# Layernorm outputs of a Mamba-2 macaron block: DMA transposes from SBUF to SBUF in place of matmul transposes

### What does this kernel compute?

```python
x = x + 0.5 * ffn(layernorm(x), W)            # ffn: x @ sign(W).T, W 1024x1024
x = x + attn(layernorm(x), ...)               # the block below
x = x + 0.5 * ffn(layernorm(x), W)

def attn(u):                                  # per core: 2 sequences x 4096 tokens x 1024
    x, z = u @ Wx.T, u @ Wz.T                 # 1024 -> 2048 each
    x = silu(causal_conv4(x))
    b, c = x @ Wb.T, x @ Wc.T                 # 8 heads x 64 states
    dt = softplus(x @ Wdt.T + b_dt)
    y = ssd_scan(x, b, c, dt, -exp(log_a)) + d_param * x
    y = groupnorm(y) * gn_w + gn_b            # over a sequence and a head
    return (y * silu(z)) @ Wout.T
```

### What does the change do?

T1, T2 and T3 become DMA transposes issued by SyncE, from `ut` in SBUF to SBUF; the matmul transposes and the ScalarE copies are gone. T1 writes to `xtm` (free at that time), T2 and T3 to `uF`. A tile of `ut` is free again when its DMA has landed. T steps follow their N steps at once in the order, the first half of N2 and T2 comes two FFN matmul groups earlier, and f and g wait per 128 tokens, not for all 512. The reloads of the Wb and Wc ring move from SyncE's queue to GpSimd's.

```diff
@@ tail_steps(m)
-        out += [("R1", m + 1), ("N1", m + 1, 0), ("N1", m + 1, 1)]
+        out += [("R1", m + 1), ("N1", m + 1, 0), ("T1", m + 1, 0), ("N1", m + 1, 1),
+                ("T1", m + 1, 1)]
     out += [("dt", m), ("c1", m), ("b", m, 0)] + gate[0]
     if nxt:
-        out += [("T1", m + 1, 0), ("N1", m + 1, 2), ("T1", m + 1, 1), ("N1", m + 1, 3)]
+        out += [("N1", m + 1, 2), ("T1", m + 1, 2), ("N1", m + 1, 3), ("T1", m + 1, 3)]
     out += [("c2", m), ("b", m, 1)] + gate[1]
-    if nxt:
-        out += [("T1", m + 1, 2), ("T1", m + 1, 3)]
...
         out.append(("E", m, k // 2, k % 2))
         if nxt and k % 2 == 1:
             out.append(("L2", m + 1, k // 2))
+        if nxt and k == 5:
+            out += [("R2", m + 1, 0), ("N2", m + 1, 0), ("T2", m + 1, 0),
+                    ("N2", m + 1, 1), ("T2", m + 1, 1)]
     if nxt:
-        out.append(("x1st", m + 1))
-    if nxt:
-        out += [("R2", m + 1, 0), ("N2", m + 1, 0), ("N2", m + 1, 1)]
+        out += [("x1st", m + 1), ("R2", m + 1, 1), ("N2", m + 1, 2), ("T2", m + 1, 2),
+                ("N2", m + 1, 3), ("T2", m + 1, 3)]
     out += [("c", m, 0)] + gate[4] + sq[4:5]
-    if nxt:
-        out += [("R2", m + 1, 1), ("T2", m + 1, 0), ("N2", m + 1, 2),
-                ("T2", m + 1, 1), ("N2", m + 1, 3)]
     out += [("c", m, 1)] + gate[5] + sq[5:6]
...
     out += [("c", m, 2)] + gate[6] + sq[6:7]
-    if nxt:
-        out += [("T2", m + 1, 2), ("T2", m + 1, 3)]
-        if m + 2 < NM:
-            out.append(("x0", m + 2))
+    if m + 2 < NM:
+        out.append(("x0", m + 2))
@@ last_steps()
-        out += [("N3", i, 0), ("N3", i, 1)]
+        out += [("N3", i, 0), ("T3", i, 0), ("N3", i, 1), ("T3", i, 1)]
...
             if k == 3:
-                out += [("T3", i, 0), ("N3", i, 2), ("T3", i, 1), ("N3", i, 3)]
-            if k == 5:
-                out += [("T3", i, 2), ("T3", i, 3)]
+                out += [("N3", i, 2), ("T3", i, 2), ("N3", i, 3), ("T3", i, 3)]
@@ sp_prog(e)
+                elif kind in ("T1", "T2", "T3"):
+                    _, m, tt = s
+                    n = NUT[s]
+                    e.wait_ge(sem["u" + kind[1]], 4 * m + tt + 1)
+                    src = ut[:, n % 2 * D:(n % 2 + 1) * D]
+                    if kind == "T1":
...
+                        e.dma_start(
+                            out=xtm[:, tt * D:(tt + 1) * D].rearrange("p (a b) -> p a b", a=KD),
+                            in_=src, transpose=True).then_inc(sem[f"ut{n % 2}"], 16)
+                    else:
...
+                        e.dma_start(
+                            out=cols(uF, KD * CH, tt * 128, KD, CH, 128),
+                            in_=src, transpose=True).then_inc(sem[f"ut{n % 2}"], 16)
@@ pool_prog(e), moved here from sp_prog(e)
+                elif kind in ("b", "c"):
+                    w_ = 8 * s[1] + s[2] + (4 if kind == "c" else 0) + NRING
+                    if w_ < 8 * NM:
+                        e.wait_ge(sem["big"], NBIG[s] + 1)
...
+                        e.dma_start(
+                            out=wr[:, w_ % NRING * INNER:(w_ % NRING + 1) * INNER],
+                            in_=sp_wbc[w_ % 8 * 128:(w_ % 8 + 1) * 128, :]
+                        ).then_inc(sem[f"wb{w_ % NRING}"], 16)
@@ pe_prog(e)
                     if kind == "x" and ot == 0:
-                        e.wait_ge(sem["t2"], 4 * (m + 1))
+                        for tt in (2, 3):
+                            n = NUT[("T2", m, tt)]
+                            e.wait_ge(sem[f"ut{n % 2}"], 16 * (n // 2 + 1))
...
-                    if q == 0:
-                        e.wait_ge(sem["t1" if kind == "f" else "t3"], 4 * (m + 1))
+                    if nh == 0:
+                        n = NUT[("T1" if kind == "f" else "T3", m, tt)]
+                        e.wait_ge(sem[f"ut{n % 2}"], 16 * (n // 2 + 1))
...
-                        mm = e.matmul(pb[:], uF[:, k * CH + tt * 128:k * CH + (tt + 1) * 128],
+                        lo = tt * D + k * 128 if kind == "f" else k * CH + tt * 128
+                        mm = e.matmul(pb[:], (xtm if kind == "f" else uF)[:, lo:lo + 128],
                                       wf[:, k * D + nh * 512:k * D + (nh + 1) * 512],
                                       start=(k == 0), stop=(k == KD - 1))
...
-                elif kind in ("T1", "T2", "T3"):
-                    _, m, tt = s
-                    e.wait_ge(sem["u" + kind[1]], 4 * m + tt + 1)
-                    pt = smallbank(s)[:].bitcast(BF16)
-                    for k in range(KD):
-                        mm = e.transpose(pt[:, k * 128:(k + 1) * 128],
-                                         ut[:, tt % 2 * D + k * 128:tt % 2 * D + (k + 1) * 128],
-                                         ident[:])
-                    mm.then_inc(sem["pc"], 1)
@@ act_prog(e)
-                elif kind in ("T1", "T2", "T3"):
-                    _, m, tt = s
-                    e.wait_ge(sem["pc"], NSMALL[s] + 1)
...
-                    e.activation(
-                        out=cols(uF, KD * CH, tt * 128, KD, CH, 128),
-                        in_=smallbank(s)[:].bitcast(BF16).rearrange("p (a b) -> p a b", a=KD),
-                        func=AF.Copy).then_inc(sem[kind.lower()], 1)
@@ dve_prog(e), N1, N2, N3
-                    if tt >= 2:
-                        e.wait_ge(sem["pc"], NSMALL[("T" + q, m, tt - 2)] + 1)
...
+                    n = NUT[("T" + q, m, tt)]
+                    if n >= 2:
+                        e.wait_ge(sem[f"ut{n % 2}"], 16 * (n // 2))
```

More of the change, by code:

```diff
@@ L157, in first_steps @@
     out = [("L1", 0, tt) for tt in range(NT)]
-    out += [("R1", 0), ("N1", 0, 0), ("N1", 0, 1), ("T1", 0, 0), ("N1", 0, 2),
-            ("T1", 0, 1), ("N1", 0, 3), ("T1", 0, 2), ("T1", 0, 3)]
+    out += [("R1", 0), ("N1", 0, 0), ("T1", 0, 0), ("N1", 0, 1), ("T1", 0, 1),
+            ("N1", 0, 2), ("T1", 0, 2), ("N1", 0, 3), ("T1", 0, 3)]
     for k in range(8):
@@ L163, in first_steps @@
             out.append(("L2", 0, k // 2))
-    out += [("x1st", 0), ("R2", 0, 0), ("R2", 0, 1), ("N2", 0, 0), ("N2", 0, 1),
-            ("T2", 0, 0), ("N2", 0, 2), ("T2", 0, 1), ("N2", 0, 3), ("T2", 0, 2),
-            ("T2", 0, 3)]
+        if k == 5:
+            out += [("R2", 0, 0), ("N2", 0, 0), ("T2", 0, 0), ("N2", 0, 1), ("T2", 0, 1)]
+    out += [("R2", 0, 1), ("N2", 0, 2), ("T2", 0, 2), ("N2", 0, 3), ("T2", 0, 3),
+            ("x1st", 0)]
     return out
@@ L234 @@
 BIG = [s for s in STEPS if s[0] in ("x", "z", "dt", "b", "c", "f", "o", "g")]
-SMALL = [s for s in STEPS if s[0] in ("T1", "T2", "T3", "Bt", "G", "D", "Y", "E", "es",
-                                      "ct", "gn")]
+SMALL = [s for s in STEPS if s[0] in ("Bt", "G", "D", "Y", "E", "es", "ct", "gn")]
+UT = [s for s in STEPS if s[0] in ("T1", "T2", "T3")]
 NBIG = {s: n for n, s in enumerate(BIG)}
 NSMALL = {s: n for n, s in enumerate(SMALL)}
+NUT = {s: n for n, s in enumerate(UT)}
 def bank_free(s):
@@ L259, in bank_free @@
         return "x3", 8 * a[0] + a[1] + 1
-    if kind in ("T1", "T2", "T3"):
-        return kind.lower(), 4 * a[0] + a[1] + 1
     if kind == "ct":
@@ L464, in sp_prog @@
                         e.wait_ge(sem[f"xt{(r - 1) % 2}"], 16 * ((r - 1) // 2 + 1))
+                    if su == 0 and m + 1 < NM:
+                        e.wait_ge(sem["big"], NBIG[("f", m + 1, 7)] + 1)
                     e.dma_start(
@@ L481, in sp_prog @@
                     ).then_inc(sem[f"y_st{j}"], 16)
[L482 to L489, removed]
-                        e.dma_start(
-                            out=wr[:, w_ % NRING * INNER:(w_ % NRING + 1) * INNER],
-                            in_=sp_wbc[w_ % 8 * 128:(w_ % 8 + 1) * 128, :]
-                        ).then_inc(sem[f"wb{w_ % NRING}"], 16)
+                elif kind in ("T1", "T2", "T3"):
[4 more added lines that the diff above has]
+                    if kind == "T1":
+                        if m == 1:
+                            e.wait_ge(sem["big"], NBIG[("f", 0, 2 * tt + 1)] + 1)
+                        elif m > 1:
+                            e.wait_ge(sem["pc"], NSMALL[("Y", m - 2, 2 + tt // 2, 3)] + 1)
+                        e.dma_start(
+                            out=xtm[:, tt * D:(tt + 1) * D].rearrange("p (a b) -> p a b", a=KD),
+                            in_=src, transpose=True).then_inc(sem[f"ut{n % 2}"], 16)
+                    else:
+                        if kind == "T2" and m > 0:
+                            e.wait_ge(sem["big"], NBIG[("z", m - 1, KI - 1)] + 1)
+                        elif kind == "T3" and m == 0:
+                            e.wait_ge(sem["big"], NBIG[("z", NM - 1, KI - 1)] + 1)
+                        elif kind == "T3":
+                            e.wait_ge(sem["big"], NBIG[("g", m - 1, 2 * tt + 1)] + 1)
+                        e.dma_start(
+                            out=cols(uF, KD * CH, tt * 128, KD, CH, 128),
```

(22 more changed lines are left out.)

### What does the profiler show before the change?

The page is one execution under the profiler, slowest core; times in us unless marked ns, Lnnn a source line. Parts: engine busy times, 40 slices in busy tenths (PEclk is TensorE's granted clock), DMA queues, the critical chain, the costliest instruction groups (busy, mean ns, idle before and its releaser), DMA issues.

```text
span 2944.6 us, 54310 instructions; the slowest of 8 cores (2932.2 to 2944.6 us)
## 1 busy us (share of the span) xinstructions
PE 2723.7 (92%) x16264; PEld 1413.1 (48%) x16264; DVE 1993.0 (68%) x3475; ACT 1555.5 (53%) x2814; POOL 394.2 (13%) x850
## 2 busy tenths in 40 slices
PE   1689999999999999989999999999787999999998
PEld 1344554545455454545555454555444444444444
DVE  2447677777767777776867777686556766666664
ACT  1456566565656656555666656566453433443441
POOL 2002121111212111111212111121211000000000
PEclk9899999999999999999999999999888999999999
DMA  9834444443444344344444434443854545445531
GB/s 154 126 99 112 125 119 110 118 112 112 112 126 116 108 123 112 112 101 116 105 125 123 114 101 121 116 105 110 178 152 145 177 153 201 154 155 192 172 110 77
DMA packets 244480, 375.22 MB, mean 127 GB/s; under 512 B 143388, under 2 KB 176228, under 8 KB 234340
## 3 DMA queue, kind: packets, MB, share of 16 engines
q1 hardware_dynamic: 227956, 267.12, 30.7%
q0 software_dynamic: 16240, 104.63, 16.0%
HBM read 224.68 MB, written 155.19 MB: 129 GB/s over the span
## 4 chain that ended last, share of the span: by engine, by line
PE 87%; DMA 4%; DVE 4%; issue 3%; ACT 2%; SPq 0%; DVEq 0%; ACTq 0%
PE pb L676 27%; PE pb L714 15%; PE pb L728 15%; PE pb L701 15%; PE pb L737 3%; PE pb L808 3%; DMA sp_z<-zst 3%; PE pb L812 2%; PE pb L687 2%; PE pb L826 2%; DVE acc L1118 1%; DMA halfc<-half 1%; PE pb L768 1%; PE pb L764 1%; PE pb L789 1%
## 5 line engine op out<-in xcount | busy, mean ns | idle before, releaser
L1118 DVE SCALAR_TENSOR_TENSOR acc<-xp,cwc,acc 128x512 f32<-128x512 bf16 x768 | 571.3, 751 | 165.9 <-ACT acc L903 100.0
L676 PE MATMUL pb<-uF,wz 128*128 128x512 bf16 x2048 | 486.6, 381 | 29.2 <-ACT zst L923 29.1
L676 PE MATMUL pb<-uF,wx 128*128 128x512 bf16 x2048 | 480.4, 382 | 1.5 <-ACT uF L887 1.5
L714 PE MATMUL pb<-wf,uF 128*128 128x512 bf16 x2048 | 467.9, 381 | 3.6 <-ACT uF L887 3.6
L701 PE MATMUL pb<-xc,wr 128*128 128x512 bf16 x2048 | 463.3, 381 | 7.3 <-DMA wr<-sp_wbc 7.3
L887 ACT ACTIVATE uF<-pb 128x1024 bf16<-128x1024 bf16 x192 | 185.2, 1017 | 295.2 <-PE pb L737 294.4
L676 PEld LDWEIGHTS pb<-uF,wz 128*128 128x128 bf16 x2048 | 198.2, 98 | 259.7 <-issue 36.6
L676 PEld LDWEIGHTS pb<-uF,wx 128*128 128x128 bf16 x2048 | 201.5, 98 | 246.7 <-issue 8.4
L701 PEld LDWEIGHTS pb<-xc,wr 128*128 128x128 bf16 x2048 | 198.0, 98 | 233.7 <-issue 12.3
L714 PEld LDWEIGHTS pb<-wf,uF 128*128 128x128 bf16 x2048 | 195.3, 98 | 219.7 <-issue 8.5
L728 PE MATMUL pb<-wz,xc 128*128 128x512 bf16 x1024 | 227.3, 382 | 5.6 <-DVE xc L1301 5.6
(11 more groups left out here) (139 smaller groups left out, 3233.8 us busy)
## 6 DMA issues: line engine op xcount, KB each, us to landing
wr<-sp_wbc SPq DMA_DIRECT2D x125, 512.0 KB, 3.6
sp_xc<-xc SPq DMA_DIRECT2D x64, 512.0 KB, 4.1
sp_z<-zst SPq DMA_DIRECT2D x128, 256.0 KB, 3.0
sp_y<-xc SPq DMA_DIRECT2D x64, 512.0 KB, 5.2
xb<-x POOLq DMA_DIRECT2D x16, 1024.0 KB, 14.0
sp_x<-xb SPq DMA_DIRECT2D x16, 1024.0 KB, 4.0
wx<-sp_y POOLq DMA_DIRECT2D x8, 2048.0 KB, 10.7
wx<-sp_z POOLq DMA_DIRECT2D x8, 2048.0 KB, 12.4
```

What stands on the lines that cost most here:

```text
L676: mm = e.matmul(pb[:], w_[:, lo:lo + 128], uF[:, k * CH:(k + 1) * CH], start=(k == 0), stop=(k == KD - 1))
L714: mm = e.matmul(pb[:], uF[:, k * CH + tt * 128:k * CH + (tt + 1) * 128], wf[:, k * D + nh * 512:k * D + (nh + 1) * 512], start=(k == 0), s ...
L1118: e.scalar_tensor_tensor(out=acc[ot % 2][:], in0=xp[:, lo + k:lo + k + CH], scalar=cw[:, ot * 4 + k:ot * 4 + k + 1], in1=acc[ot % 2][:], o ...
```

### How fast was the old version?

| | before |
|---|---|
| time, median of 3 | 2945.64 us (2945.45 to 2947.96) |
| span of the profiled execution, slowest core | 2944.6 us |
| spans of the 8 cores | 2932.2 to 2944.6 us |
| TensorE busy | 2723.7 us, 92% |
| VectorE, ScalarE, GpSimd busy | 1993.0, 1555.5, 394.2 us |
| ScalarE copies into uF (192) | 185.2 us, 1017 ns each |
| matmul transposes of ut (1536) | 103.6 us |
| hardware DMA queue, software DMA queue | 30.7% and 16.0% of 16 engines' span |

### What was predicted before the run?

Taking the kernel as TensorE-bound outside its first 200 us, the prediction summed 2945.6 - 85 (transposes) + 16 (block stalls) + 3 (last T3) + 18 (start) = 2898 us, range 2866 to 2955 us.

### Faster or slower?

Run time went down by 1.3%.

| | before | after |
|---|---|---|
| time, median | 2945.64 us | 2908.42 us (2901.59 to 2918.93) |
| ratio to before | 1 | 0.9865 (0.9839 to 0.9891) |
| span of the profiled execution, slowest core | 2944.6 us | 2900.0 us |
| TensorE busy | 2723.7 us | 2644.0 us |
| ScalarE busy | 1555.5 us | 1376.1 us |

What follows compares the result with a forecast made beforehand.

Steps and rivals of the forecast that it cites:

- 0.445 us a step, 85 us in all: TensorE's matmul transposes after the first 200 us: 192 token blocks at 0.445 us come off the path, 85 us.
- the 185 us of ScalarE copies: ScalarE's copies of the transposed tiles: off the path, so their removal alone should bring nothing.
- the start: First T1 passes DMA engines saturated with weights from 50 to 75 us, first T2 follows: adds 18 us.
- two rounds: First T1 must pass the weight loads in two rounds, as the ring holds two blocks; within the 18 us added.
- 1 us of stall for each of 16 blocks: T2 DMA transposes nearly fit before the first Wx matmul; 1 us of stall allowed per block, 16 us.
- the tightest place: T2, last first-FFN matmul to first Wx matmul: 14.2 us without transposes, for eviction, statistics, normalisation and two DMA transposes.
- the 6 to 8 that I gave to two of them: Last two T2 DMA transposes before the first Wx matmul: 6 to 8 us, beside x1 store and ring load.
- the last T3: The only T3 without a whole output projection of matmuls ahead of it: adds 3 us.
- moving the Wb and Wc loads to GpSimd's queue: Adds a little latency to loads that have about 7 us; counted as nothing.
- The strongest way to a slower kernel: T2 transposes land near worst case, every block stalls some 8 us: 128 us, time near 3010 us; chance of slower 0.15.

### Why the forecast held, and which terms were off

The main cause of the outcome is TensorE's work: 1536 matmul transposes stood one behind another in the chain of waits of an engine that is the limit from 200 us on. I put that at 0.445 us a step, 85 us in all. With seven eighths of nearly all of them left out of the kernel before, it took 67 us less (54 to 79), where the same figure makes 72; in the trace of the change, the last stage lost 28.3 us of the 28.5 that its 64 steps make, and on three of eight cores fourteen blocks lost 49 to 51 us of 49.8. This step was right. The new order of the steps and the waits per 128 tokens were not run alone; their share in the gain is not shown.

I said that the 185 us of ScalarE copies are off the path. With the copies cut to an eighth, and all matmul transposes kept, the ratio was 0.9971 (0.9936 to 1.0007). That agrees with nothing gained, and the interval leaves room for 19 us.

I said that the start costs 18 us, because the first T1 must go through the weight loads in two rounds and the first T2 follows. The place and the cause were right and the size was off: the first Wx matmul starts at 116.3 us and not at 84.9, 31 us later. The first T1 transpose took 32.4 us from issue to landing. The DMA engines took one packet of the transposes for one of the weight loads (290 against 289 from 64 to 76 us), but 256 bytes against 6.8 KB in the mean, so the transposes had under 4% of the bytes. By the time the first two had landed, the loads were over and everything behind was quick (3.06 us for the last T2). The two rounds were not the cost, one such passage was. Two runs bear this out. With the first block's T1 and T2 done by matmul again, the kernel took 2868.4 us, 40 us less than the change as it is (36 by the ratios). With the large weight loads issued only after the first T1, that T1 landed in 3.3 us, but the first T2 then took 46.4 us and the time stayed at 2906.7 us. It landed with 324 weight packets still to come, so it had not waited for the end of the loads.

I allowed 1 us of stall for each of 16 blocks and named the stretch between the last first-FFN matmul and the first Wx matmul, where T2 has to land, as the tightest place. It is, and the size was right for the core that set the time of the trace: fourteen blocks got 36.2 us shorter where their steps make 49.8, so 13.6 us are missing, most of them in two blocks. But the stalls come in few blocks and not as 1 us in each. In a block with a small stall the last T2 transpose takes 9.3 us, more than the 6 to 8 that I gave to two of them, and TensorE waits 1.5 us. In a bad block it takes 10.75 us, TensorE waits 3.0 us, and the matmuls behind run at a granted clock of 0.86 for some 12 us. Over all cores 0 to 15 us are missing, where before all eight cores agreed within 1.1 us over the same blocks. In one timed run the slowest core had a mean clock of 0.967, against 0.973 to 0.978 in the profiled one, and took 2917.3 us; whether late T2 transposes explain all of that was not traced.

For the last T3 I allowed 3 us. It cost nothing: from the normalisation to the first matmul of g went 5.3 us before and 4.5 us after, as g now waits for 128 tokens and not for all 512. Before:

```profile
2919.40 0.54 DVE ut L1095
...
2924.69 15.67 PE pb L714 x64
```

After:

```profile
2876.33 0.54 DVE ut L1097
...
2877.00 3.69 DMA uF<-ut
...
2880.82 15.40 PE pb L740 x64
```

I counted nothing for moving the Wb and Wc loads to GpSimd's queue. Against the kernel before that is right (TensorE waits 5.2 us for them, 7.3 before), but the reason was thin. Had they stayed on SyncE's queue, they would have stood behind transposes that wait for VectorE: that version took 2919.6 us, 11 to 16 us more than the change as it is, with 28.3 us of waits for them in place of 5.2.

The sum was 2898 us, the time 2908.42 us. The term that was mis-sized is the start: 18 us forecast, 31 us measured, 35 with what the eight steps there give back. In the profiled execution the other terms make up for most of it (13.6 us of stalls and not 16, nothing for the last T3, and 9.4 us that the last block's stretch is shorter than its steps explain, where one wait for ScalarE went from 12.5 to 2.9 us), and it came out at 2901.6 us. That wait varies from core to core, so this part of the agreement is luck. The other three executions were 6 to 17 us slower. The strongest way to a slower kernel, 8 us of stall in every block, did not come about: blocks 5 to 6 us longer occur, two in fifteen on the slowest core.

### What carries over to other kernels?

Where one engine is the limit nearly throughout, work moved from it to DMA pays almost in full, if each transfer is issued early enough for its landing under load (9 to 11 us here for one that takes 3 alone). Treat the program's first transfers apart: a DMA of many small packets, issued while large loads run on the other queue, gets on only by one small packet for each large one. Keep the first block on the compute engines; here 8 of 192 steps cost 31 to 40 us, as much as the whole change gained. And when a queue takes on transfers that wait for another engine, move out those that do not.

### What did the runs show of the hardware that I had not expected?

- The DMA engines took packets from the hardware and the software queue one for one: 290 against 289 in 12 us of the changed kernel, 727 against 725 in 32 us with the weight loads moved behind the first T1. The transposes' packets have 256 bytes and those of the weights 6.8 to 7.3 KB in the mean, so a 256 KB transpose (1056 packets) took 32.4 and 46.4 us there and 3.06 us behind the loads.
- With the ring loads on SyncE's queue, a wait of about 2 us ahead of sixteen matmuls cost nearly as much again in clock in the block that was looked at: 5.30 us for the group in place of 3.45, at a granted clock of 0.68.
